# A fused two-layer decoder on one core: value rows awaited singly, gate weights on ScalarE, a new order of hi/lo roundings

## What was changed

- V(n) waits for its own value row n; before, V(0) waited for the last row of the four. The pass over the bank of R3 by P1q is unchanged.
- The weight `norm_w` is multiplied into the gate by ScalarE, as a second pass right after the sigmoid (`Copy` with a scale per partition); before, VectorE did it (`gate_weight`). The weight comes with the decay matrix, in two more columns.
- In `l1a_even` VectorE does V(1) before the multiplication of C12k. ScalarE rounds the next weights (`opened(3)`, `opened(4)`) before gates 11 and 21; before, `opened(4)` stood between gate 22 and R3. The output weights are rounded behind R2. GpSimd's order follows.
- In the last pair the context's hi copies move between the value rows, and two of its four lo parts go from GpSimd to VectorE. The sum `both_heads(0)` on GpSimd then stands behind two context parts and not four.
- On the way into the stage, GpSimd makes the first weights of slot 1 ahead of `sums_lo(3, 0)`, ScalarE rounds the weight sums ahead of the tokens, and VectorE does two of the `first_whole` earlier.

```diff
@@ -193,7 +193,7 @@
         PR = sb("probs", [P, 4, 512])
-        DT = sb("decay", [P, 256])
+        DT = sb("decay", [P, 258])
         IDN = sb("identity", [P, P])
@@ -664,12 +663,12 @@
             pool.wait_ge(ou_full, OU["l0f"] + B)
+            first_weights(1)
             pool.wait_ge(ln_x, 4 * B)
+            pool.memset(SQ[:], 0.0).then_inc(y_zero, 1)
             sums_lo(3, 0)
-            first_weights(1)
+            split(2, SLOT["l1a"][2])
             sums_lo(4, 0)
-            split(2, SLOT["l1a"][2])
-            pool.memset(SQ[:], 0.0).then_inc(y_zero, 1)
             sums_lo(1, 0)
@@ -677,16 +676,16 @@
                 sums_lo(4, i + 1)
+                split_lo(0, i + (SLOT["l1a"][0] + 1))
                 sums_lo(1, i + 1)
-                split_lo(0, i + (SLOT["l1a"][0] + 1))
                 next_weights(3, i + 2, i + 1)
+                next_weights(4, i + 2, i + 1)
                 split_lo(2, i + (SLOT["l1a"][2] + 1))
-                next_weights(4, i + 2, i + 1)
             sums_lo(3, HG - 1)
...
             sums_lo(4, HG - 1)
+            split_lo(0, SLOT["l1a"][0] + HG - 1)
             sums_lo(1, HG - 1)
-            split_lo(0, SLOT["l1a"][0] + HG - 1)
             split_lo(2, SLOT["l1a"][2] + HG - 1)
@@ -699,10 +698,10 @@
 
+            for c in range(2):
+                ctx_lo_again(c)
+            split_lo(0, SLOT["l1x"][0])
             split_lo(3, SLOT["l1x"][3])
-            split_lo(0, SLOT["l1x"][0])
-            for c in range(KC):
-                ctx_lo_again(c)
             both_heads(0)
@@ -1106,8 +1105,7 @@
                 t = i * B + (hf * HB + n)
-                if n == 0:
-                    pe.wait_ge(la_fm, ev + 1)
+                pe.wait_ge(la_fm, ev + 1)
                 pe.wait_ge(sc_done, t + (SC["l1a"] + 3))
@@ -1131,7 +1129,7 @@
                 old = i is not None
-                V = lambda n: weighted(i, 1, n, event(i, "R7")) if old else None
+                V = lambda n: weighted(i, 1, n, event(i, f"R{4 + n}")) if old else None
                 O = lambda n: output_l1a(i, 1, n) if old else None
@@ -1162,7 +1160,7 @@
                 new = p is not None
-                V = lambda n: weighted(i, 0, n, values)
+                V = lambda n: weighted(i, 0, n, i * 16 + (8 + n))
                 O = lambda n: output_l1a(i, 0, n)
@@ -1630,11 +1628,15 @@
 
-            def gate(i, n):
+            def gate(i, p, n):
 
...
                 act.activation(g, g, ACT.Sigmoid).then_inc(la_gs, 1)
+                k = ["11", "21", "22", "12"].index(n)
+                act.wait_ge(la_gs, p * 4 + (k + 1))
+                act.wait_ge(dt_in, p * 16 + 16)
+                act.activation(g, g, ACT.Copy, scale=DT[:, 256 + PLACE_OF[n][0]:257 + PLACE_OF[n][0]]).then_inc(la_gw, 1)
 
@@ -1658,23 +1660,23 @@
                 V(1)
-                gate(i, "11")
+                if more:
+                    opened(3, p + 1)
+                gate(i, p, "11")
                 V(2)
...
                 V(3)
+                R(1)
                 if more:
-                    opened(3, p + 1)
-                R(1)
+                    opened(4, p + 1)
+                gate(i, p, "21")
+                R(2)
                 if old:
...
                     weight_hi(2, p + SLOT["l1a"][2])
-                gate(i, "21")
-                R(2)
-                gate(i, "22")
-                if more:
-                    opened(4, p + 1)
+                gate(i, p, "22")
                 R(3)
-                gate(i, "12")
+                gate(i, p, "12")
 
@@ -1685,8 +1687,12 @@
                     V(3)
-                    for n in range(5, 8):
-                        row_value(i, n)
+                    row_value(i, 5)
+                    act.wait_ge(c2_in, 16 * KC)
+                    for c in range(KC):
+                        act.activation(CH[:, c, :], CR[:, c, :], ACT.Copy).then_inc(c2_hi, 1)
+                        if c in (1, 3):
+                            row_value(i, 6 + c // 2)
                     return
@@ -1715,13 +1721,14 @@
             row_value(None, 3)
-            act.wait_ge(la_t, 4 * HB)
-            for j in (1, 2, 3, 0):
-                act.activation(TH[:, j], TW4[:, j], ACT.Copy).then_inc(la_thi, 1)
             act.wait_ge(x_saved, 32)
...
             sums_hi(3, 0)
-            first_out(None, "P1q", 0)
+            act.wait_ge(la_t, 4 * HB)
+            for m, j in enumerate((1, 2, 3, 0)):
+                act.activation(TH[:, j], TW4[:, j], ACT.Copy).then_inc(la_thi, 1)
+                if m == 1:
+                    first_out(None, "P1q", 0)
             summed(None, "C11q")
@@ -1738,11 +1745,8 @@
             l1a_odd(HG - 1, None)
+            weight_hi(0, SLOT["l1x"][0])
             weight_hi(3, SLOT["l1x"][3])
-            weight_hi(0, SLOT["l1x"][0])
-            act.wait_ge(c2_in, 16 * KC)
-            for c in range(KC):
-                act.activation(CH[:, c, :], CR[:, c, :], ACT.Copy).then_inc(c2_hi, 1)
             weight_hi(1, SLOT["l1x"][1])
@@ -2277,6 +2281,11 @@
 
+            def first_whole(b):
+                at = (slice(None), slice(None), slice(b * S, (b + 1) * S))
+                dve.wait_ge(lt_done, LT[3] + b + 1)
+                dve.tensor_tensor(BF[at], f32(XTH[at]), f32(XTL[at]), ALU.add).then_inc(la_bf, 1)
+
             def add_up(b):
@@ -2296,6 +2305,8 @@
             row_lo(3, 3)
+            for b in range(2):
+                first_whole(b)
             add_up(7)
@@ -2306,7 +2317,7 @@
                 dve.wait_ge(sc_full, i * B + (SC["l1a"] + hf * HB + 2 * (j // 2) + 2))
-                dve.tensor_tensor(part(PR, j), score(j), DT[:], ALU.mult).then_inc(sc_done, 1)
+                dve.tensor_tensor(part(PR, j), score(j), DT[:, 0:256], ALU.mult).then_inc(sc_done, 1)
 
@@ -2356,12 +2367,6 @@
                 multiplied(i, f"R{n}", dst, value_bank[fill(i, f"R{n}")[0]][:, 0:256])
-
-            def gate_weight(p, n):
-                h, hf = ((0, 0), (1, 0), (1, 1), (0, 1))[n]
-                g = gate_half(hf)[:, h, :]
-                dve.wait_ge(la_gs, p * 4 + (n + 1))
-                dve.tensor_scalar(g, g, NW[:, bass.ds(p * 2 + h, 1)], None, ALU.mult).then_inc(la_gw, 1)
 
@@ -2392,14 +2397,13 @@
                 O(0)
+                V(1)
                 queries_keys(i, "C12k")
-                V(1)
                 if old:
...
                 O(1)
-                gate_weight(p, 0)
                 V(2)
@@ -2415,12 +2419,9 @@
                 R(2)
-                gate_weight(p, 1)
                 c22(i, "g")
                 R(3)
-                gate_weight(p, 2)
                 c12(i, "g", u + 2)
-                gate_weight(p, 3)
 
@@ -2447,6 +2448,9 @@
                         unpack(n - 4)
+                        c = n - 4
+                        dve.wait_ge(c2_hi, c + 1)
+                        dve.tensor_tensor(CL[:, c, :], CR[:, c, :], f32(CH[:, c, :]), ALU.subtract).then_inc(c2_ready, 1)
                     return
@@ -2466,6 +2470,7 @@
                 queries_keys(i, "C21q")
+                dve.wait_ge(la_gw, i * 4 + 4)
                 decayed(i, 1, 2)
@@ -2485,10 +2490,6 @@
 
-            def first_whole(b):
-                at = (slice(None), slice(None), slice(b * S, (b + 1) * S))
-                dve.tensor_tensor(BF[at], f32(XTH[at]), f32(XTL[at]), ALU.add).then_inc(la_bf, 1)
-
             def token_sums(b):
@@ -2508,8 +2509,7 @@
 
-            for b in range(HB):
-                dve.wait_ge(lt_done, LT[3] + b + 1)
+            for b in range(2, HB):
                 first_whole(b)
@@ -2804,6 +2804,7 @@
     decay = decay.reshape(HG, 2, P, S).transpose(0, 2, 1, 3).reshape(HG, P, 256)
+    decay = np.concatenate([decay, g[L1 + "norm_w"].reshape(HG, 2, P).transpose(0, 2, 1)], 2)
     experts = (np.arange(E * R)[None, :] // R == np.arange(E)[:, None]).astype(np.float32)
@@ -2813,7 +2814,7 @@
         lora_wq=blocks(g[F0 + "Wq"].T), expert_rows=experts.reshape(E, KC, P),
-        norm_w=g[L1 + "norm_w"].reshape(2 * HG, P).T, one=np.ones((P, 1), np.float32),
+        one=np.ones((P, 1), np.float32),
         block_mask=(np.arange(P)[:, None] % 32 // HD == np.arange(2)[None, :]).astype(np.float32),
...
     nc = bacc.Bacc("TRN2", target_bir_lowering=False, num_devices=1,
```

More of the change, by code:

```diff
@@ L46 @@
 OU_ORDER = ["taylor", "ffn", "l0x", "l0f", "l1a", "l1x", "l1f"]
-CONSTS_IN = ["local_point", "discount", "bias", "lora_keys", "lora_wq", "expert_rows", "norm_w",
+CONSTS_IN = ["local_point", "discount", "bias", "lora_keys", "lora_wq", "expert_rows",
              "one", "block_mask", "q3", "q3_norm"]
@@ L230, in build @@
         LCR = sb("lora_coef_rows", [P, KC, B])
-        NW = sb("norm_w", [P, 2 * HG])
         ONE = sb("one", [P, 1])
@@ L422, in build @@
         block = ctx.enter_context(nc.Block())
-        CONSTS = [LP[:], DC[:], BIAS[:], KEYS[:], LQ[:], SEL[:], NW[:], ONE[:], BM[:], Q3[:], QN[:]]
+        CONSTS = [LP[:], DC[:], BIAS[:], KEYS[:], LQ[:], SEL[:], ONE[:], BM[:], Q3[:], QN[:]]
```

## What the kernel has to compute

```python
# 32 heads of 128; x is the layer-normed input, 2 sequences of 512 tokens
qkv  = silu(x @ qkv_w.T)                       # q, k, v of every head
kv_next = kv * block_decay + (k * k_decay).T @ v
attn = ((q @ k.T) * diag_decay) @ v + (q * q_decay) @ kv
xf   = attn * rsqrt(mean(attn * attn, over all heads) + 1e-5)
gate = sigmoid(x @ gate_w.T)
x    = x + (gate * (norm_w * xf)) @ out_w.T
...
# afterwards: cross attention with ctx_4096, then a 3-bit dequantised product
```

## The kernel as it stood

| | |
|---|---|
| median time of 3 runs | 2527.43 us (2527.04 to 2529.03) |
| the profiled execution: its time, its span | 2529.31 us, 2526.8 us |
| busy: TensorE, its weight loads | 2349.1 us (93%), 1982.7 us (78%) |
| busy: VectorE, ScalarE, GpSimd | 1555.0 us (62%), 977.3 us (39%), 932.5 us (37%) |
| chain that ended last | TensorE 80%, VectorE 10%, GpSimd 3%, ScalarE 3%, issue 3% |

### Profiler output for the unedited kernel

One profiled execution on the slowest core, in us unless ns is written; L12 is line 12 of the kernel. 1 busy time (PEld: TensorE's weight loads), 2 busy tenths in 40 slices (PEclk: granted clock), 3 DMA queues, 4 the chain that ended last, 5 costly groups with the idle time before them and its releaser, 6 DMA issues.

```text
span 2526.8 us, 39899 instructions
## 1 busy us (share of the span) xinstructions
PE 2349.1 (93%) x12939; PEld 1982.7 (78%) x12939; DVE 1555.0 (62%) x3284; ACT 977.3 (39%) x2383; POOL 932.5 (37%) x676
## 2 busy tenths in 40 slices
PE   6999899999999999999799999999999999987898
PEld 5787788888889888877687777877777777775556
DVE  6545544444444444455777777777777777767777
ACT  2111344444444444442333333333333333333774
POOL 3445332222322222314334444444444444414452
PEclk9999999999999999999899999999999999998999
DMA  3210221111211112100211111111111111120000
GB/s 114 75 50 27 89 77 50 66 51 50 79 54 50 66 50 68 65 34 18 73 48 44 44 42 37 35 44 44 44 44 44 37 42 42 44 94 17 1 1 34
DMA packets 39522, 125.27 MB, mean 50 GB/s; under 512 B 5032, under 2 KB 7464, under 8 KB 39472
## 3 DMA queue, kind: packets, MB, share of 16 engines
q1 hardware_dynamic: 39472, 124.64, 14.5%
HBM read 120.43 MB, written 4.19 MB: 49 GB/s over the span
## 4 chain that ended last, share of the span: by engine, by line
PE 80%; DVE 10%; issue 3%; POOL 3%; ACT 3%; DMA 0%; DVEq 0%; ACTq 0%; POOLq 0%; SPq 0%
PE pj L763 14%; PE pj L764 14%; PE pj L765 14%; PE ou L763 7%; PE ou L765 6%; PE ou L764 6%; PE pv L953 2%; PE tp L763 2%; PE sc L1102 2%; PE sc L937 2%; PE pv L1115 2%; PE tp L765 2%; PE tp L764 2%; DVE act_lo L2376 1%; DVE keys_second L2350 1%
## 5 line engine op out<-in xcount | busy, mean ns | idle before, releaser
L551 POOL TENSOR_TENSOR w_lo<-raw,w_hi 128x1024 fp32r<-128x1024 f32 x100 | 245.5, 2456 | 686.9 <-ACT w_hi L1464 647.4
L763 PE MATMUL ou<-w_hi,act_hi 128*128 128x512 f32 x684 | 277.7, 406 | 37.3 <-DVE act_lo L2376 30.3
L1875 DVE TENSOR_TENSOR x<-x,ou 128x512 f32<-128x512 f32 x192 | 130.8, 684 | 249.5 <-PE ou L765 249.1
L763 PE MATMUL pj<-xt_hi,w_hi 128*128 128x512 f32 x622 | 263.6, 424 | 8.8 <-DVE w_lo L2027 2.5
L764 PE MATMUL ou<-w_lo,act_hi 128*128 128x512 f32 x684 | 268.2, 392 | 0.0
L765 PE MATMUL ou<-w_hi,act_lo 128*128 128x512 f32 x684 | 267.8, 392 | 0.0
L764 PE MATMUL pj<-xt_lo,w_hi 128*128 128x512 f32 x622 | 253.9, 408 | 0.0
L765 PE MATMUL pj<-xt_hi,w_lo 128*128 128x512 f32 x622 | 252.4, 406 | 0.0
L645 POOL TENSOR_TENSOR sums_lo<-raw,sums_hi 128x768 fp32r<-128x768 f32 x48 | 89.0, 1854 | 329.8 <-ACT sums_hi L1608 329.8
L763 PEld LDWEIGHTS ou<-w_hi,act_hi 128*128 128x128 f32 x684 | 129.5, 189 | 81.9 <-issue 50.1
L630 POOL TENSOR_TENSOR w_lo<-raw,w_hi 128x768 fp32r<-128x768 f32 x48 | 88.0, 1833 | 264.0 <-ACT w_hi L1601 263.7
(11 more groups left out here) (362 smaller groups left out, 6432.8 us busy)
## 6 DMA issues: line engine op xcount, KB each, us to landing
raw<-in_l1a_w SPq DMA_DIRECT2D x80, 512.0 KB, 3.3
raw<-in_l0x_w SPq DMA_DIRECT2D x64, 512.0 KB, 4.3
side<-in_side SPq DMA_DIRECT2D x32, 512.0 KB, 4.0
raw<-in_ffn_w SPq DMA_DIRECT2D x15, 512.0 KB, 3.3
raw<-in_l0f_w SPq DMA_DIRECT2D x6, 512.0 KB, 3.8
raw<-in_l1x_w SPq DMA_DIRECT2D x6, 512.0 KB, 3.8
raw<-in_taylor_w SPq DMA_DIRECT2D x5, 512.0 KB, 6.8
x<-in_x SPq DMA_DIRECT2D x2, 1024.0 KB, 7.4
```

The costliest lines, as they stand in the source:

```text
L551: pool.tensor_tensor(WL[:, s, :], RAW[:, s, :], f32(WH[:, s, :]), ALU.subtract).then_inc(w_ready[s], 1)
L763: pe.matmul(out, wh, xh, start=first, stop=False)
L1875: dve.tensor_tensor(dst, dst, ou[bank][:], ALU.add).then_inc(x_done, 1)
```

## A guess before measuring

The prediction took TensorE as the bound of the linear attention, standing still only where it waits. Savings of 32, 20, 20 and 8 us sum to 80; less 12 given back, 68 us saved: 2459 us, between 2438 and 2492 us.

## On the chip

Change in run time: -3.6%.

The kernel after takes 2437.23 us (median of 4 runs, 2434.42 to 2438.26) against 2527.23 us before in the same comparison: the ratio is 0.9641, 95% interval 0.9624 to 0.9657, so 90 us or 3.6% faster.

The account below looks back on a forecast made before the run.

Parts of the forecast that it names:

- the per-row wait does not open the path by itself: V(0)'s wait for the last value row shrinks, not vanishes, since P1q needs R3's bank: 14 times 2.3 us, 32 us.
- The prediction's own placing of the row: R3's product before the change at 1468.60 us; the prediction said it should come near 1467.
- what brings the last row forward: Ahead of R3, 2.20 us VectorE weighing and 0.83 us ScalarE rounding go; a new ScalarE pass adds about 0.6 us.
- the clock: Behind the long wait TensorE ran 3.25 us at clock 0.56; without that wait, 1.4 us a step, 20 us saved.
- the wait for act_lo: An output product's 1.4 us wait ends as V(1) no longer queues behind a 1.83 us multiplication: 14 times, 20 us.
- 12 us given back: Taken off the gain for waits elsewhere, above all gate 12's second pass ahead of V(0)'s rounding on ScalarE: 12 us.
- behind the loop: After the last pair, TensorE's 15.2 us wait for the sum of squares behind four GpSimd context parts shrinks by 8 us.
- the way into the stage: The part ahead of the linear attention loop, left uncounted in the prediction.

## Looking back

### Why the prediction had the direction and missed the size

**The main cause.** Before, three late pieces held TensorE in nearly every step of the linear attention: 2.7 us for the last value row, 1.4 us for an act_lo (the lo part of the gated result) at the second output product of the even half, and 1.3 us for the act_lo of the first output product behind that value row. The third was hidden in 11 of 14 steps, where TensorE ran at half clock for some 3 us behind the longest wait and so came later itself. The change closed all three. A step went from about 65.65 to 59.90 us. In a step before that ran at full clock, the waits fell by 2.4, 1.4 and 1.3 us and TensorE's busy time by 0.6 us. With the gate's weighing and the order of the roundings put back together the kernel took 2489.8 us, 52.6 us more than the 2437.2 us of the changed one; with the two orders ahead of the second output product put back (VectorE's multiplication of a key piece ahead of the gating, GpSimd's lo part behind its sums) it took 2460.1 us, 22.9 us more. Added up, which no run tested, that is 75.5 us of the 90. The rest is of the size of the separate waits per value row (4.0 us when put back, at the edge of the noise), 5.1 us on the way into the stage and 2.9 us behind the loop; these last two are read from the traces and were not tried alone.

**Right: the per-row wait does not open the path by itself.** The prediction said that P1q, the first product of the next pair, needs the bank of the last value row, so the wait would shrink only as that row's multiplication came sooner, by 2.3 us in each of 14 steps (32 us saved). The wait is 0.26 us and no longer 2.7, and 37.8 us of waits fell to 3.7 us. With V(0), the product that uses the values, waiting for the last row again, the kernel took 2441.2 us, 4.0 us more. The prediction's own placing of the row does not give its 2.3 us: 1.6 us sooner and 0.45 us of V(0) make 2.05. Counted from the multiplication of the row before, the last one came 2.3 us sooner (5.7 us behind it before, 3.4 us after).

**Right in kind, too simple in its parts: what brings the last row forward.** The prediction took 2.20 us of weighing on VectorE and 0.83 us of rounding on ScalarE (1.2 us with its second piece) off the way to that row. Put back alone they cost 8.7 and 14.2 us, together 52.6 us. The weighing lasts 2.20 us only where GpSimd makes a 2.4 us lo part beside it; with the roundings at their new places, on ScalarE and in GpSimd's order, it is 0.84 us.

**Right size, wrong mechanism: the clock.** The prediction took 1.4 us a step, 20 us in all, for the half clock behind the long wait, from the one stretch of 3.25 us at 0.56. The slower matmuls did take 1.3 us: TensorE's busy time is 61.3 us in steps at a mean clock of 0.97 to 0.98 and 60.0 us in those at 1.00. But both kinds of step took 65.6 to 65.7 us, all but one, which took 66.8 us. So the clock by itself cost about 1 us in the whole loop. What was gained in its place is the wait of 1.3 us for the first act_lo, 14 x 1.3 = 18 us; that this is close to 20 us is luck. It came because VectorE no longer weighs two gate pieces between the last value row and the first gating: with the weighing alone put back, TensorE waited 1.0 us for this act_lo in every step, at a clock of 1.00. The other part of the busy time, 60.0 us against 59.4 us at the same clock, was in no term: 14 x 0.6 = 8 us. With the wait at the second output product back in the step it is 59.66 us at a clock of 1.00, so part of it goes with the number of standstills; where the rest lies the rows do not show. The windows here show 0.50 and 1.00 for the clock, and values between them where a stretch holds a change of level. The Trainium skill, TensorE: Matmul & The Clock Gate, Part 1, states that the granted clock takes only the half or the full rate; the trace agrees.

**Right size, wrong mechanism: the wait for act_lo.** The prediction took 20 us off because the gating V(1) no longer queues on VectorE behind a multiplication of 1.83 us. At that place 15 waits of 1.4 us, 21 us, are gone. But with that order alone put back the kernel took 2441.7 us, 4.4 us more; with GpSimd's order put back as well it took 2460.1 us. The act_lo of that place before:

```profile
1446.46 1.63 DVE L2376 TENSOR_TENSOR act_lo<-side,act_hi 128x256 fp32r<-128x256 f32 x1 [0.56 <-ACT act_hi L1645]
```

The 1.83 us were a 0.69 us operation held by GpSimd's sums, and this act_lo behind it, at 1.63 us instead of 0.43, was held a second time, by a lo part on GpSimd. I had read the first collision as a plain duration and had not seen that GpSimd's new order, that lo part before its sums, removes the second.

**The step that failed: 12 us given back.** The prediction took 12 us off the gain for waits that a faster TensorE would meet, above all the second ScalarE pass of the last gate piece ahead of the first act_hi. Nothing was given back in the loop: VectorE's busy time in a step fell by 5.6 us, ScalarE's rose by 2.7 us to 27.4 us of 59.9, TensorE idles 0.5 us. That pass does stand there, and the first act_lo is done 0.13 us before its product is due; the term had a true place and no size. Without it the sum would have been 80 us saved, 2447 us. With the terms as the rows have them it is 34 + 21 + 18 us for the three waits, 8 us of busy time, 5 us ahead of the loop and 3 us behind it: 89 of the 90 us.

**Mis-sized: behind the loop, 2.9 us and not 8.** The wait of 15.2 us for the sum of squares behind GpSimd's four context parts is gone, as forecast. In its place TensorE waits 11.1 us for the last value row, whose multiplication now stands on VectorE behind a context part; ScalarE's sigmoid for it had ended at 2195.63 us. VectorE's timeline after:

```profile
2194.83 2.49 DVE L1979 TENSOR_SCALAR q_tmp<-q_int 128x256 int32<-128x256 int32 x1
2197.36 2.47 DVE L1981 TENSOR_TENSOR q_tmp<-q_tmp 128x256 int32<-128x256 int32 x1
2199.86 2.47 DVE L1983 CAST w_bytes<-q_tmp 128x256 uint8<-128x256 int32 x1
2202.14 2.25 DVE L2453 TENSOR_TENSOR ctx_lo<-ctx_again,ctx_hi 128x1024 fp32r<-128x1024 f32 x1
2204.31 0.41 DVE L2361 TENSOR_TENSOR probs<-side,pj 128x256 f32<-128x256 f32 x1
```

GpSimd's two context parts and two weight parts fill 2192.3 to 2202.0 us without a break, and VectorE's integer operations, 0.3 to 0.5 us each where GpSimd rests, take 2.5 us each beside them. The work was moved from the engine that was waited for onto the engine that the next step waits for. Whether that value row placed ahead of the unpacking and the context part would give these microseconds was not tried.

**Left out: the way into the stage, 5.1 us.** I had put no number on it.

### What to carry to other kernels

When one engine is the bound and the others have fixed orders, follow the late semaphore back through every queue that it passes, and compare the duration of each operation there with its usual one: a stretched one was, in this kernel, a collision with GpSimd, which a new order on GpSimd ended. A low clock behind a standstill has a price only if nothing else holds the next product: compare a step at the low clock with one at the full clock before counting it, for the slower matmuls may only cover another wait. Do not add up effects of single edits; here 8.7 and 14.2 us made 52.6 us together. And take nothing back for "waits elsewhere" without checking the slack of the next wait in the rows: here 0.13 us was enough.

### What the runs showed of the hardware

- VectorE's operations with both inputs in SBUF were held when they started behind one of GpSimd's: a multiplication of 0.69 us took 1.83 us and ended 0.55 us after GpSimd's sums_lo did; the gating right behind it, which reads PSUM, ran beside GpSimd's next lo part of 2.84 us and took its usual 0.41 us. The Trainium skill, SBUF — State Buffer, Terms, states that the port pair of VectorE and GpSimd is held for the full instruction and that the loser fully blocks; the multiplication's end fits that.
- A weighing pass with one tensor input in SBUF was stretched as well: 2.20 us where it started behind a lo part of GpSimd, against a median of 0.49 us over the 64 passes.
- TensorE's granted clock stayed at 1.00 across a standstill of 1.3 us repeated in 14 steps. It fell to 0.50 behind 7 of 14 standstills of 2.1 us and 11 of 14 of 2.7 us, in some at once and in some about 1 us after work had resumed. The steps with and without the low clock were equally long, 63.84 to 63.88 us with the 2.1 us and, all but one, 65.6 to 65.7 us with the 2.7 us.
